# Four-row-group spread matmuls, an in-place PSUM reciprocal, bf16 operands read from the upper halves of fp32 tiles, and a new instruction order, in a fused attention + MoE-attention + FFN kernel

### What is the reference?

```python
def _L0_ffn_ref(x, router_w, router_b, wq, bq, wk, bk, wv, bv, wo, bo):
    logits = x @ router_w + router_b
    probs = jax.nn.softmax(logits, axis=-1)
    _, top2 = jax.lax.top_k(probs, 2)
    for e in range(e_total):
        member = (top2 == e).any(-1)
        w_tok = jnp.where(member, probs[..., e], 0.0)
        ...
        att = jnp.einsum('bqhd,bkhd->bhqk', q, k) * sm_scale
        att = jnp.where(validg[:, None, None, :], att, -1000000000.0)
        att = jax.nn.softmax(att, axis=-1)
        y = jnp.einsum('bhqk,bkhd->bqhd', att, v).reshape(b, s, d)
        y = y @ wo[e] + bo[e]
        out = out.at[bidx, order].add(wg[..., None] * y)
    return out

def _L1_xattn_ref(query, key_value, Wq, bq, Wk, bk, Wv, bv, Wo, bo):
    ...
    attn = jnp.einsum('bhqd,bhkd->bhqk', q, k) * scale
    attn = jnp.clip(attn, -CLAMP, CLAMP)
    attn = jax.nn.softmax(attn, axis=-1)
    ...

def _L1_ffn_ref(x, w_gate, w_up, w_down):
    gate = fp4_linear(x, w_gate)
    y = fp4_linear(x, w_up)
    h = jax.nn.silu(gate) * y
    return fp4_linear(h, w_down)

x = x + _L0_xattn_ref(_layernorm(x, axis=-1), ctx_768, ...)
x = x + _L0_ffn_ref(_layernorm(x, axis=-1), ...)
x = x + _L1_xattn_ref(_layernorm(x, axis=-1), ctx_768, ...)
x = x + _L1_ffn_ref(_layernorm(x, axis=-1), ...)
```

### What does the change do?

- `moe_spread`: four matmuls that each used all 128 rows of the array become four that use 32 rows each, on the four row groups, and write to two pairs of banks instead of one bank. For this `moe_sums` puts the denominators of group g in rows 32g to 32g+31, `spread_rows` is a quarter of its size, set up in nine POOL instructions instead of three, and `moe_attended` is two instructions of 256 columns instead of one of 512.
- `moe_weights`: the reciprocal is written back to PSUM and read from there.
- Maximum rounds: the bf16 copies of k, q and the cross query are dropped; TensorE reads the upper 16 bits of each fp32 element in place (a view with a step of 4 bytes). This removes 16 POOL multiplies, 8 ACT copies of 512 columns and 8 of 128.
- Cross-attention shift: the clamp moves from a 16-column instruction before the transpose to the copy after it, which moves from ACT to DVE (`cross_mv`). The maxima are written directly as bf16.
- The gate and up weights are rounded in two halves.
- The order of all four lists and the homes in PSUM are new.

```diff
@@ PE
+            def upper(ap):
+                return ap.bitcast(BF16).rearrange("p (t two) -> p t two", two=2)[:, :, 1]
...
             def moe_max(b, slot, at0, at1):
-                pe.wait_ge(s["kbf_s"], b + 1)
-                pe.wait_ge(s["qbf_s"], 2 * b + slot + 1)
+                pe.wait_ge(s["k_s"], b + 1)
+                pe.wait_ge(s["qslot_s"], 2 * b + slot + 1)
...
-                        last = mm(ps[i // 2][:, i % 2, g * P:(g + 1) * P], q_bf[rows_of(i), b % 2, slot, g, :],
-                                  k_bf[rows_of(i), b % 2, g, :], start=False, stop=True, skip_group_check=True)
+                        last = mm(ps[i // 2][:, i % 2, g * P:(g + 1) * P], upper(q_slot[rows_of(i), b % 2, slot, g, :]),
+                                  upper(k_sb[rows_of(i), b % 2, g, :]), start=False, stop=True, skip_group_check=True)
...
-                for g in range(G):
+                for i in range(G):
                     for slot in range(2):
-                        for i in range(G):
-                            last = mm(ps[rows_of(i), 0:P], den_rows[:, 4 * slot + g].rearrange("p a c -> p (a c)"),
+                        for g in range(G):
+                            last = mm(ps[rows_of(g), 0:P], den_rows[:, 4 * slot + i].rearrange("p a c -> p (a c)"),
                                       p_sb[:, 2 * (g // 2) + i // 2, i % 2, g % 2, slot * P:(slot + 1) * P],
-                                      start=g == 0 and slot == 0, stop=g == G - 1 and slot == 1, skip_group_check=True)
+                                      start=i == 0 and slot == 0, stop=i == G - 1 and slot == 1, skip_group_check=True)
...
-            def moe_spread(b, at):
+            def moe_spread(b, at0, at1):
...
-                ps = take("e", b, at, (s["a_s"], b + 1))
+                ps = (take_pair(at0, (s["a_s"], 2 * b + 1)), take_pair(at1, (s["a_s"], 2 * b + 2)))
+                home["e", b] = at0, at1
                 for g in range(G):
-                    last = mm(ps[:, g * P:(g + 1) * P], spread_rows[:, g].rearrange("p h d -> p (h d)"), w_rec[:],
+                    last = mm(ps[g // 2][:, g % 2, 0:P], spread_rows[rows_of(g)].rearrange("p h d -> p (h d)"), w_rec[rows_of(g), :],
                               start=True, stop=True)
...
             def cross_max(b, at0, at1):
-                    last = mm(ps[i // 2][:, i % 2, :], qx_bf[rows_of(i), :], kx_heads[rows_of(i), b % 2], start=True, stop=True)
+                    last = mm(ps[i // 2][:, i % 2, :], upper(qx[rows_of(i), :]), kx_heads[rows_of(i), b % 2], start=True, stop=True)
@@ POOL
-            def moe_qbf(b, slot):
-                ...
-                pool.tensor_tensor(q_bf[:, b % 2, slot], q_sb[:, b % 2], selT[:, b, slot, :].unsqueeze(1).to_broadcast([P, G, P]),
-                                   ALU.mult).then_inc(s["qbf_s"], 1)
-            def moe_qslots(b):
+            def moe_qslot(b, slot):
...
                 if b >= 2:
                     pool.wait_ge(s["s_ps"], 2 * (b - 2) + 2)
-                for slot in range(2):
-                    done = pool.tensor_tensor(q_slot[:, b % 2, slot], q_sb[:, b % 2],
-                                              selT[:, b, slot, :].unsqueeze(1).to_broadcast([P, G, P]), ALU.mult)
-                done.then_inc(s["qslot_s"], 1)
+                pool.tensor_tensor(q_slot[:, b % 2, slot], q_sb[:, b % 2], selT[:, b, slot, :].unsqueeze(1).to_broadcast([P, G, P]),
+                                   ALU.mult).then_inc(s["qslot_s"], 1)
@@ ACT
-                copy(k_bf[:, b % 2].rearrange("p g t -> p (g t)"), ps).then_inc(s["kbf_s"], 1)
...
-                act.activation(qx_bf[:], ps[:, 0:P], ACT.Identity, scale=L1_SCALE, bias=bq1_s[:])
...
-                copy(mvx[:], bank[home["cx", b]][:, 0:P]).then_inc(s["mvx_s"], 1)
@@ DVE
-                dve.reciprocal(rec[:], bank[home["den", b]][:, 0:P]).then_inc(s["den_s"], 1)
+                ps = bank[home["den", b]][:, 0:P]
+                dve.reciprocal(ps, ps).then_inc(s["den_s"], 1)
...
-                dve.tensor_tensor(w_rec[:], rec[:], wselT[:, b, :], ALU.mult).then_inc(s["rw_s"], 1)
+                dve.tensor_tensor(w_rec[:], ps, wselT[:, b, :], ALU.mult).then_inc(s["rw_s"], 1)
...
-                dve.tensor_tensor(a_sum[:].rearrange("p g t -> p (g t)"), bank[home["e", b]],
-                                  own[:].rearrange("p g t -> p (g t)"), ALU.mult).then_inc(s["a_s"], 1)
+                dve.tensor_tensor(a_sum[:, 2 * r:2 * r + 2, :], pair[home["e", b][r]][:, :, 0:P], own[:, 2 * r:2 * r + 2, :],
+                                  ALU.mult).then_inc(s["a_s"], 1)
...
-                dve.tensor_scalar(combx[:, :, 0], shift_f[:], -CLAMP, CLAMP, ALU.max, ALU.min).then_inc(s["combx_s"], 1)
+            def cross_mv(b):
+                dve.wait_ge(s["cx_ps"], b + 1)
+                if b >= 1:
+                    dve.wait_ge(s["xs_ps"], 2 * b)
+                dve.tensor_scalar(mvx[:], bank[home["cx", b]][:, 0:P], -CLAMP, CLAMP, ALU.max, ALU.min).then_inc(s["mvx_s"], 1)
```

More of the change, by code:

```diff
@@ L117, in mixed_layers_kernel @@
         n_v, n_e = sb("n_v", [P, D]), sb("n_e", [P, D])
-        h_absmax, h_scale, h_rec = (sb(n, [P, 6 * D // FB]) for n in ("h_absmax", "h_scale", "h_rec"))
-        h_v, h_e = sb("h_v", [P, 6 * D]), sb("h_e", [P, 6 * D])
+        h_absmax, h_scale, h_rec = (sb(n, [P, 3 * D // FB]) for n in ("h_absmax", "h_scale", "h_rec"))
+        h_v, h_e = sb("h_v", [P, 3 * D]), sb("h_e", [P, 3 * D])
         g_tanh, gated = sb("g_tanh", [P, I]), sb("gated", [P, I])
@@ new lines, in _ @@
+            front_dots(0, 7); front_nrm(0, 4); front_ft(1, 6); setup_bv(7); front_n1T(1, 4); front_rt(0, 5)
+            front_fv(1, 4); front_dots(1, 6); front_nrm(1, 4); front_n2T(0, 6); front_logits(0, 6); moe_q(0, 5)
+            front_sel(0, 6); front_rt(1, 4); moe_k(0, 5); front_cT(2, 6); moe_max(0, 0, 0, 1); moe_v(0, 6)
+            front_wrows(0, 4); setup_out_bias(7); moe_max(0, 1, 0, 1); front_wsel(0, 4); front_ft(2, 5)
+            cross_kv(0, 0); front_n2T(1, 7); setup_ffn(0, 4); moe_mv(0, 5); front_logits(1, 7); moe_k(1, 6)
@@ new lines, in _ @@
+            moe_q(1, 7); moe_scores(0, 0, 0, 1); front_sel(1, 6); cross_kv(1, 7); moe_q(2, 4); front_n1T(2, 6)
+            front_sel(2, 5); moe_max(1, 0, 0, 1); front_fv(2, 6); moe_values(0, 0, 7); front_dots(2, 6)
+            moe_scores(0, 1, 0, 2); front_nrm(2, 6); moe_q(3, 2); moe_max(1, 1, 0, 2); moe_sums(0, 6)
+            front_rt(2, 2); front_sel(3, 3); moe_mv(1, 4); moe_k(2, 5); moe_v(1, 4); front_wrows(1, 5)
+            moe_max(2, 0, 0, 1); moe_scores(1, 0, 2, 3); moe_values(0, 1, 0); front_wsel(1, 1); moe_max(2, 1, 1, 2)
@@ new lines, in _ @@
+            moe_scores(1, 1, 0, 3); moe_k(3, 2); moe_mv(2, 4); moe_values(1, 0, 5); moe_spread(0, 0, 3)
+            moe_sums(1, 3); moe_max(3, 0, 0, 3); front_n2T(2, 5); moe_values(1, 1, 4); moe_out(0, 2)
+            front_logits(2, 5); moe_max(3, 1, 0, 3); moe_scores(2, 0, 1, 2); moe_q(4, 0); moe_spread(1, 1, 3)
+            moe_v(2, 1); moe_scores(2, 1, 1, 2); cross_n3T(0, 6); front_sel(4, 7); moe_k(4, 1); moe_mv(3, 7)
+            moe_values(2, 0, 2); moe_out(1, 7); moe_max(4, 0, 0, 2); moe_sums(2, 6); front_sel(5, 7)
@@ new lines, in _ @@
+            moe_scores(3, 0, 0, 1); moe_values(2, 1, 4); cross_q(0, 6); moe_v(3, 7); moe_max(4, 1, 0, 1)
+            moe_scores(3, 1, 2, 3); front_wrows(2, 0); moe_q(5, 1); cross_max(0, 1, 2); front_sel(6, 6)
+            moe_mv(4, 7); moe_k(5, 0); moe_spread(2, 1, 3); moe_values(3, 0, 1); cross_n3T(1, 4); cross_shifts(0, 6)
+            moe_out(2, 7); cross_scores(0, 0, 1); cross_q(1, 6); moe_values(3, 1, 7); cross_shifted(0, 0)
+            front_wsel(2, 6); cross_shifted(0, 1); cross_max(1, 0, 2); moe_sums(3, 7); moe_scores(4, 0, 0, 1)
@@ new lines, in _ @@
+            cross_values(0, 4); moe_q(6, 6); cross_n3T(2, 7); cross_shifts(1, 4); cross_out(0, 5)
+            moe_max(5, 0, 0, 1); moe_v(4, 6); cross_kv(2, 7); moe_scores(4, 1, 0, 2); cross_scores(1, 1, 3)
+            front_sel(7, 0); moe_v(5, 1); cross_shifted(1, 0); moe_k(6, 0); moe_max(5, 1, 1, 2); cross_shifted(1, 1)
+            cross_q(2, 0); moe_values(4, 0, 1); moe_spread(3, 1, 3); cross_values(1, 0); cross_max(2, 1, 2)
+            moe_mv(5, 6); moe_sums(4, 7); moe_out(3, 6); moe_scores(5, 0, 0, 1); cross_scores(2, 2, 3)
@@ new lines, in _ @@
+            cross_shifts(2, 0); moe_values(4, 1, 1); cross_shifted(2, 0); cross_out(1, 2); cross_shifted(2, 1)
+            moe_max(6, 0, 1, 2); moe_scores(5, 1, 0, 3); moe_q(7, 2); moe_spread(4, 0, 2); cross_values(2, 3)
+            cross_kv(3, 6); cross_n3T(3, 7); moe_max(6, 1, 0, 2); cross_out(2, 7); cross_q(3, 6); setup_ffn(1, 7)
+            moe_k(7, 2); tail_n4T(0, 7); moe_values(5, 0, 3); moe_max(7, 0, 0, 2); moe_out(4, 6); setup_ffn(2, 7)
+            cross_max(3, 0, 1); moe_sums(5, 6); moe_values(5, 1, 7); moe_v(6, 4); cross_shifts(3, 7)
@@ new lines, in _ @@
```

(89 more changed lines are left out.)

252 lines of the change are left out of this document (68 added, 184 removed).

### What did one profiled run look like?

How to read it: one execution, slowest core, us unless ns; L and a number is a source line. 1 busy time by engine, 2 the same in 40 slices (tenths; PEclk the granted TensorE clock), 3 DMA queues, 4 the chain that set the end, 5 groups by cost and what they waited for, 6 DMA issues and landing times.

```text
span 252.9 us, 7792 instructions
## 1 busy us (share of the span) xinstructions
PE 218.5 (86%) x2985; PEld 155.6 (62%) x2985; DVE 190.0 (75%) x384; ACT 150.8 (60%) x406; POOL 143.5 (57%) x220
## 2 busy tenths in 40 slices
PE   0678979999999998999999999999999997975553
PEld 0428847878676777668776766576567665552332
DVE  8762585576659479397589769999998999898870
ACT  3863398974789754872883885664764736333120
POOL 3066499397777078751342485376645947576421
PEclk9999999999999999999999999999999998897795
DMA  5501300000000000000000000000000000000000
GB/s 153 143 24 44 99 0 0 4 3 3 0 6 0 3 3 0 3 4 3 3 4 3 3 3 0 3 4 4 1 3 13 0 3 12 0 13 13 0 21 21
DMA packets 7892, 3.90 MB, mean 15 GB/s; under 512 B 2231, under 2 KB 7857, under 8 KB 7857
## 3 DMA queue, kind: packets, MB, share of 16 engines
q1 hardware_dynamic: 6272, 2.63, 3.9%
q10 hardware_dynamic: 1584, 0.79, 1.1%
HBM read 2.89 MB, written 0.52 MB: 14 GB/s over the span
## 4 chain that ended last, share of the span: by engine, by line
PE 66%; DVE 16%; issue 8%; ACT 5%; POOL 3%; ACTq 1%; POOLq 0%; DVEq 0%
PE pair L363 6%; PE pair L389 6%; PE pair L377 6%; PE pair L300 5%; DVE pair L1377 3%; PE pair L401 3%; PE pair L325 2%; PE pair L477 2%; PE pair L455 2%; PE pair L413 2%; PE pair L480 2%; PE pair L335 2%; PE pair L244 2%; PE pair L298 2%; PE pair L515 2%
## 5 line engine op out<-in xcount | busy, mean ns | idle before, releaser
L1330 DVE TENSOR_REDUCE comb<-pair 128x8 bf16<-128x1024 f32 x32 | 38.2, 1224 | 9.3 <-PE pair L340 9.2
L1006 ACT ACTIVATE p_sb<-pair 128x1024 f32<-128x1024 f32 x32 | 31.6, 1021 | 16.5 <-PE pair L367 16.4
L1377 DVE TENSOR_SCALAR pair<-pair 128x1024 f32<-128x1024 f32 x16 | 19.2, 1226 | 7.1 <-PE pair L455 7.1
L625 POOL TENSOR_SCALAR ln_var<-ln_sq 128x1 f32<-128x1 f32 (+2 forms) x22 | 4.3, 196 | 35.4 <-ACT junk L835 35.4
L722 POOL TENSOR_TENSOR q_slot<-q_sb,selT 128x512 f32<-128x512 f32 x16 | 18.2, 1156 | 9.0 <-PE pair L367 9.0
L713 POOL TENSOR_TENSOR q_bf<-q_sb,selT 128x512 bf16<-128x512 f32 x16 | 18.5, 1161 | 5.1 <-ACT q_sb L964 2.5
L1365 DVE TENSOR_REDUCE shift_f<-pair 128x8 f32<-128x1024 f32 x16 | 19.2, 1217 | 0.4 <-PE pair L441 0.3
L363 PE MATMUL pair<-q_slot,k_sb 32*128 32x256 f32 x256 | 18.4, 399 | 1.1 <-issue 0.7
L377 PE MATMUL pair<-p_sb,v_sb 128*32 128x256 f32 x256 | 17.1, 384 | 0.0
L1067 ACT ACTIVATE px<-pair 128x1024 f32<-128x1024 f32 x16 | 16.1, 1025 | 1.4 <-PE pair L466 1.3
L389 PE MATMUL pair<-p_sb,den_rows 128*32 128x128 f32 x512 | 15.6, 274 | 0.0
(11 more groups left out here) (248 smaller groups left out, 618.9 us busy)
## 6 DMA issues: line engine op xcount, KB each, us to landing
out_dram<-result SPq DMA_DIRECT2D x8, 64.0 KB, 1.6
wq_load<-in_L_ffn_wq_dram ACTq DMA_DIRECT2D x1, 256.0 KB, 3.1
wk_load<-in_L_ffn_wk_dram ACTq DMA_DIRECT2D x1, 256.0 KB, 3.7
wv_sb<-in_L_ffn_wv_dram ACTq DMA_DIRECT2D x1, 256.0 KB, 4.3
wo_sb<-in_L_ffn_wo_dram SPq DMA_DIRECT2D x16, 16.0 KB
x_sb<-in_x_dram SPq DMA_DIRECT2D x1, 256.0 KB, 4.3
x_sb<-in_x_dram SPq DMA_DIRECT2D x1, 192.0 KB, 3.0
c_sb<-in_ctx_dram SPq DMA_DIRECT2D x1, 192.0 KB, 4.3
```

What stands on the lines that cost most here:

```text
L1006: act.activation(p_sb[:, 2 * gp + r].rearrange("p k a t -> p (k a t)"), pair_row[home["s", b, gp][r]], ACT.Exp).then_inc(s["exp_s"], 1)
L1330: dve.tensor_reduce(comb[:, b % 2, slot, 2 * r:2 * r + 2, :, 0].rearrange("p i g -> p (i g)"), pair[home["mx", b, slot][r]][:].rearrange(" ...
L1377: dve.tensor_scalar(ps, ps, -CLAMP, CLAMP, ALU.max, ALU.min).then_inc(s["clip_s"], 1)
```

### What were the times without the change?

| | |
|---|---|
| time, median of 3 runs | 255.75 us (255.62 to 258.15) |
| time of the profiled execution | 254.65 us |
| its span in the profile | 252.9 us |
| mean granted TensorE clock | 0.969 |
| TensorE (PE) busy | 218.5 us, 86% |
| VectorE (DVE) busy | 190.0 us, 75% |
| ScalarE (ACT) busy | 150.8 us, 60% |
| GpSimd (POOL) busy | 143.5 us, 57% |
| TensorE on the chain that ended last | 66% of the span |

### What was expected?

TensorE was taken to bound the middle, with VectorE as full from 160 to 220 us. Savings of 4.2 + 2 - 1, about 5 us, gave 250.7 us, between 245.5 and 256.0 us.

### What happened to the run time?

Slower: a run takes 1.3% more time than it did.

The changed kernel took 260.6 us (median; 259.01 to 264.3), the kernel before 256.95 us (median of all its four runs, 255.62 to 259.81). The ratio is 1.0126, 95% interval 1.0069 to 1.0183: slower by 1.3%, about 3.3 us. Some runs fall into a slower state of the chip (here the one of 264.3 us), and the ratios leave these out, so they differ a little from the quotient of the medians. The profiled execution took 259.08 us, with a span of 257.1 us against 252.9.

What follows compares the result with a forecast made beforehand.

Steps and rivals of the forecast that it cites:

- TensorE time of the spread: 64 spread matmuls on TensorE, moved to four row groups, would fall from 9.1 to 2.3 us, saving about 6.8 us.
- How much of it arrives: Of 6.8 us saved on TensorE, 4.2 us before 160 us comes nearly whole; later some 2 us is kept.
- VectorE gains nothing: On VectorE a 3.5 us clamp goes, a 2.5 us one comes, and halving the product adds about 1 us.
- Operands with a step of 4 bytes: In the maximum rounds, TensorE's matmuls might run slower on such operands; part of the 259 us case.
- the way to a slower kernel: Slower maximum matmuls and half-used spread pairs cost TensorE over 6.8 us mid-kernel: about 259 us; slower by over 1%: 0.13.
- Two pairs of banks: The spread's two pairs, with the single q buffer, tie steps closer together and give back about 1 us.
- The order as neutral or better: New lists carry no charge; after 160 us some 2 us is kept only if they move VectorE work forward.
- the drain: Last 33 us, a chain of the last batches through all engines, neither TensorE nor VectorE full; stays as it is.

### Why was the prediction wrong?

The prediction said 250.7 us (245.5 to 256.0) and 70% for faster; the changed kernel took 260.6 us, slower by 1.3%. The main cause is the new order of the instruction lists: with the spread put back on all rows the new order took 264.2 us (ratio to the kernel before 1.030), and the old order with the other new operations took 255.4 us (0.995). That is about 9 us for the order, together with the second pair of banks that the spread holds and the halved product and weights, which no run parts from it. The row groups then gave about 4.5 us back (1.030 to 1.013). One place of the order is shown by itself: with VectorE's bias spread (0.24 us) moved forward in its list, the scales of the down weights back, and the weights of the first front ahead of the cosine of the second, the new order took 256.7 us (0.999).

Point by point:

- **TensorE time of the spread** (said: 9.1 to 2.3 us, 6.8 us saved). It took 4.0 us, so 5.1 us were saved. The estimate scaled the time per matmul of longer groups on the row groups (16 records in 1.15 us, 0.072 us each) to groups of eight records: one record lasts 0.32 us on average, and the eight of a batch take 0.50 us together, 0.062 us each, where 0.036 was forecast. The direction was right, the term a third too large.
- **How much of it arrives** (said: before 160 us nearly whole, 4.2 us, and some 2 us after). In the new order this held: about 4.5 us arrived by the ratios, and in the traces 4.2 us between the first spread and the last, for about 4.5 us of TensorE time. In the old order it did not. With half of the spread's matmuls left out there, 3.6 us less TensorE time, the traces show only 0.5 us by the last spread (at 200 us) and 0.9 us at the end; the measured times say 1.1 us by the medians (254.4 against 255.4 us) and 2.3 us by the ratios (0.986 against 0.995), which is within the noise. The new waits there were for ScalarE (`p_sb`, `mv`), while the waits for VectorE's maxima stayed as long as they were.
- **VectorE gains nothing** (said). It was busy for 190.6 us, 190.0 before. Its clamp was rightly sized (said 2.5 us, measured 2.2), and so was the halved product (said 1 us more, measured 0.8). One gain was missed: the product with the reciprocal fell from 531 to 291 ns, 2 us in all. In the old order the new operations without the row groups moved the time by half a per cent (0.995, interval 0.990 to 1.000).
- **Operands with a step of 4 bytes** were the first half of the way to a slower kernel that the prediction named (said: slower maximum matmuls and pairs of banks held too long, 259 us). They cost nothing: 7.0 us for 256 matmuls, against 6.9. The forecast of that way, 259 us, lies near the measured time, but by chance: in the changed kernel neither of its halves happened.
- **Two pairs of banks** (said: give back about 1 us, or, as the second half of the way to 259 us, more than 6.8 us). In the new order TensorE stood for only 0.2 us before the spreads and 0.4 us for the product. In the old order the same spread took the kernel to 276.5 us: TensorE stood for 7.7 us before the spreads and 7.2 us for the product that frees their banks, and the granted clock fell to 0.91 from 45 to 160 us. So the row groups could not be put into the old order as it stood, and the prediction took them for an exchange of one instruction. The Trainium skill, page "TensorEngine Tiling (Array Packing)", section "Gotcha 1: PSUM Pressure", says that "Different row tiles cannot access same PSUM bank simultaneously"; by that rule four row groups need four banks, as this kernel has it. No run here tried two in one bank. The traces of the old order agree with the pressure that the section names (7.7 and 7.2 us of waits), that of the new order shows hardly any (0.2 and 0.4 us).
- **The order as neutral or better** is the step that failed. The sum charged nothing for new lists; it took the waits of the old profile, subtracted work, and counted 2 us more for the case that the new order moves VectorE's work forward. But the old lists left TensorE only 1.9 us idle from 45 to 100 us and 1.6 us from 100 to 160 us, so a new order had little to win there and much to lose. From 100 to 160 us it left 4.1 us idle. Most clearly it lost in the front: VectorE's 0.24 us for the bias spread stood behind a maximum of 1.2 us and 1.2 us of work on weights. TensorE waited 2.21 us, and its next matmuls ran slow until about 41 us. With that one place mended the kernel took 256.7 us (0.999, interval 0.995 to 1.003), so this place is worth the whole measured loss against the kernel before (1.3%).
- **The clock of TensorE** had no term. In the changed kernel the granted clock is 0.89 from 30 to 45 us, behind the wait of 2.21 us; in the mended one, whose longest wait there is 0.85 us, it is 1.00, and in the kernel before, which waits 1.48 us, also 1.00. The two levels are 2.4 and 1.2 GHz. A group that takes 1.07 us took 1.68 us there. In this trace the slow matmuls cost 1.6 us on top of the wait, and 2.5 us of span were won back by mending the place, since the mended kernel has 1.3 us of other waits there. In the trace of the new order with the spread on all rows the same wait of 2.21 us was followed by slow matmuls until about 47.5 us, and from the end of the wait to the first exact scores it took 3.0 us more. So the price of one wait differed from trace to trace. The Trainium skill, page "TensorE: Matmul & The Clock Gate", section "Part 1: The HAM clock gate", names this gate, with 1.2 GHz for the idle and 2.4 GHz for the busy engine; the trace agrees (0.89 behind the wait, 1.00 without it).

What stays open: the mended new order still gains nothing over the old one, though its spread takes 5.1 us less of TensorE, so some 5 us of the forecast's miss have no cause shown. Its trace shows 4.3 us idle from 100 to 160 us, against 1.6 us in the kernel before, in waits of 0.2 to 0.6 us, most of them for VectorE's clips and ScalarE's exponentials. Its last `x3` starts 2.7 us later (230.1 against 227.4 us); from there to the end it is 24.5 us against 25.5, so the drain stayed about as it was, at a granted clock of 0.73 against 0.81 from 220 to 253 us. Whether another order that has room for two pairs of banks would avoid these waits was not tried.

### What carries over to other kernels?

In a kernel where one engine is 97% busy through its middle, a new order of the lists is a term of its own: look through each list for cheap instructions that another engine needs soon and that stand behind work nobody waits for, above all in the first 50 us, since 2.3 us lost there were still 2.2 us at the last `x3` of the program, 195 us later. A cheaper instruction that needs more of a shared resource (here four banks for one) must be costed with the waits for it: the same spread saved about 4.5 us in an order made for it and cost about 21 us in one that was not (276.5 against 255.4 us). And look at the matmuls behind an idle stretch of TensorE: behind the wait of 2.21 us they ran slow, which cost 1.6 us in one trace and 3.0 us more than that in another.

### What did the runs show of the hardware?

- A VectorE product of 128x128 fp32 with both inputs in SBUF took 0.80 to 0.88 us in the three cases in which it started under a POOL product of 128x512, 0.33 and 0.51 us under a shorter one (128x128, 0.46 us), and 0.29 us in the three in which POOL was idle at its start. With one input in PSUM it took 0.29 us in all eight cases, POOL busy or not. Three lines from the timeline of the kernel before:

```profile
77.08 1.16 POOL L713 TENSOR_TENSOR q_bf<-q_sb,selT 128x512 bf16<-128x512 f32 x1
77.58 0.80 DVE L1341 TENSOR_TENSOR w_rec<-rec,wselT 128x128 f32<-128x128 f32 x1
109.06 0.29 DVE L1341 TENSOR_TENSOR w_rec<-rec,wselT 128x128 f32<-128x128 f32 x1
```

  and one of the old order with the reciprocal written back to PSUM:

```profile
94.03 1.15 POOL L716 TENSOR_TENSOR q_slot<-q_sb,selT 128x512 f32<-128x512 f32 x1
94.47 0.29 DVE L1325 TENSOR_TENSOR w_rec<-pair,wselT 128x128 f32<-128x128 f32 x1
```

- TensorE read bf16 operands with a step of 4 bytes, both the moving one and the weights, at the speed of packed ones: in the old order 214 ns a matmul with either; in the changed kernel 220 ns, with its slow stretch, and 214 ns with that mended.
